# Gathering the first tiles of two batches as columns of 64 rows each, in a ragged-neighbour quantile GNN

**Profiler page.** How to read it: one execution, slowest core, us unless ns; L and a number is a source line. 1 busy time by engine, 2 the same in 40 slices (tenths; PEclk the granted TensorE clock), 3 DMA queues, 4 the chain that set the end, 5 groups by cost and what they waited for, 6 DMA issues and landing times.

```text
span 548.5 us, 9805 instructions
## 1 busy us (share of the span) xinstructions
PE 391.4 (71%) x2985; PEld 233.3 (43%) x2985; DVE 454.6 (83%) x1817; ACT 259.1 (47%) x771; POOL 377.2 (69%) x389
## 2 busy tenths in 40 slices
PE   3594868688006586782989586784798788888886
PEld 0281534445005255271546265272456444564234
DVE  4678989999999978999999978989999869975412
ACT  5734545464315666544318765310318822374441
POOL 6005777777777777777787777777777777777600
PEclk9996886958556689585988789686888678978798
DMA  8984877679411358468125248311126121241102
GB/s 283 291 288 131 196 186 208 186 170 189 102 25 24 26 20 304 123 223 184 25 42 43 24 42 201 64 29 22 25 42 80 26 27 24 45 83 25 24 0 41
DMA packets 56991, 56.11 MB, mean 102 GB/s; under 512 B 41320, under 2 KB 43240, under 8 KB 56936
## 3 DMA queue, kind: packets, MB, share of 16 engines
q1 hardware_dynamic: 29288, 39.96, 22.9%
q0 software_dynamic: 11008, 11.29, 18.5%
q10 hardware_dynamic: 16640, 4.20, 3.5%
HBM read 49.13 MB, written 6.29 MB: 101 GB/s over the span
## 4 chain that ended last, share of the span: by engine, by line
DVE 38%; POOL 23%; PE 20%; issue 10%; ACT 4%; DMA 3%; POOLq 1%; SPq 0%; DVEq 0%; ACTq 0%
POOL arena L592 23%; DVE arena L841 9%; DVE arena L850 7%; PE ps L1323 4%; DVE onehot L646 4%; PE ps L1263 3%; PE ps L1301 2%; ACT arena L1134 2%; DMA adj_ring<-in_adj 2%; PE ps L1345 2%; PE ps L1338 2%; ACT parts L1152 1%; PE ps L1277 1%; DVE top_hot L707 1%; PE ps L1288 1%
## 5 line engine op out<-in xcount | busy, mean ns | idle before, releaser
L592 POOL DMA_INDIRECT arena<-table,nidx x344 | 368.7, 1072 | 140.8 <-issue 104.2
L841 DVE TENSOR_TENSOR arena<-arena 128x128 f32<-128x128 f32 (+1 forms) x416 | 110.4, 310 | 28.9 <-DMA arena<-table,nidx 23.3
L1323 PE MATMUL ps<-arena,ident 128*128 128x128 f32 (+1 forms) x280 | 73.2, 413 | 47.6 <-ACT arena L1134 47.6
L1134 ACT ACTIVATE arena<-arena,wgt 128x64 f32<-128x64 f32 x352 | 85.6, 339 | 43.5 <-DVE arena L850 43.5
L850 DVE TENSOR_TENSOR arena<-arena 128x128 f32<-128x128 f32 (+1 forms) x392 | 103.3, 305 | 1.2
L1323 PEld LDWEIGHTS ps<-arena,ident 128*128 128x128 f32 x280 | 51.9, 243 | 68.6 <-ACT arena L1134 58.3
L1058 ACT ACTIVATE signs<-adj_ring,below 128x1024 f16<-128x1024 f32 x64 | 73.0, 1149 | 6.0 <-DMA adj_ring<-in_adj 5.8
L1338 PE MATMUL ps<-onehot,parts 128*128 128x512 f16 x112 | 38.9, 495 | 22.2 <-DVE onehot L646 9.9
L1251 PE MATMUL ps<-signs,eyes 128*128 128x512 f16 x128 | 51.6, 548 | 0.0
L1159 ACT ACTIVATE o_sb<-ps 128x512 f32<-128x512 f32 x16 | 9.5, 597 | 68.8 <-PE ps L1345 60.1
L1263 PE MATMUL ps<-signs,top_hot 128*128 128x256 f16 x256 | 41.8, 341 | 0.0
(11 more groups left out here) (164 smaller groups left out, 532.9 us busy)
## 6 DMA issues: line engine op xcount, KB each, us to landing
adj_ring<-in_adj SPq DMA_DIRECT2D x64, 512.0 KB
arena<-table,nidx POOLq DMA_INDIRECT x344, 2.9
table<-xh ACTq DMA_DIRECT2D x8, 256.0 KB, 2.7
h_rows<-xh ACTq DMA_DIRECT2D x8, 256.0 KB, 3.4
xr<-in_x SPq DMA_DIRECT2D x8, 256.0 KB, 7.8
out<-yb SPq DMA_DIRECT2D x6, 256.0 KB, 2.6
out<-yb SPq DMA_DIRECT2D x4, 128.0 KB, 2.1
xh<-in_x SPq DMA_DIRECT2D x1, 256.0 KB, 2.9
```

The source lines that it names most:

```text
L592: pool.indirect_dma_start(out=wires(g, k)[:, s, r * len(GROUPS[g]) + i, :], out_offset=None, in_=tables[b][:, :], in_offset=bass.IndirectO ...
L841: mins.append(note(nc.vector.tensor_tensor(G[:, mn, :, :], G[:, sa, :, :], G[:, sb_, :, :], ALU.min)))
L1134: last = act.activation(col, col, ACT.Copy, scale=wgt[:, b % NB, r0 + t, r:r + 1])
L1323: last = nc.tensor.matmul(bank[:, fill:fill + n, :], ident[:, :], G[:, where[r], :, :], start=first and r == 0, stop=False, skip_group_che ...
```

**Timings so far.**

| | before |
|---|---|
| time, median of 3 | 547.93 us |
| profiled execution: time, its span | 550.27 us, 548.5 us |
| VectorE (DVE) busy | 454.6 us, 83% |
| TensorE (PE) busy | 391.4 us, 71% |
| GpSimd (POOL) busy, issue of DMAs between them not counted | 377.2 us, 69% |
| ScalarE (ACT) busy | 259.1 us, 47% |
| granted TensorE clock, mean | 0.798 of full speed |

**Task.**

```python
def layer(x, adj, mask, W1, b1, W2, b2):          # x here: (8, 1024, 64)
    adj_ = where(eye, 1, adj)
    nb = (adj_ > 0) & ~eye;  m = nb.sum(-1);  rank = cumsum(nb, -1) - 1
    skip = where(m > 10, (m + 1) // 2, 1)
    removed = nb & (skip > 1) & mask & ((rank + 1) % skip == 0)
    valid = where(removed | removed.T, 0, adj_) > 0
    # for each node and channel: 0.25, 0.5 and 0.75 quantile over its neighbours, interpolated
    agg = 0.25 * q(x, valid, 0.25) + 0.5 * q(x, valid, 0.5) + 0.25 * q(x, valid, 0.75)
    return (relu((x + agg) @ W1 + b1) @ W2 + b2) * mask

h = relu((x - mean(x)) / sqrt(var(x) + 1e-5))      # over the 64 channels
out = x + layer(h, adj, nodemask, W1, b1, W2, b2)
```

**Patch.** The first tiles (128 rows of highest degree) of the two batches of a group were gathered as two columns of 128 rows with 14 slots each. Now the upper 64 rows of both make one column (class LOW, 14 slots) and the lower 64 rows of both another (class HIGH, 8 slots): 22 gathers instead of 28 for a group, 320 instead of 344 in all. For the odd batch the two halves of the tile lie swapped, so that each batch's rows stand on partitions of their own in both columns; index lists and weights are copied once more for these columns, and after the sums ScalarE puts the four quarters together. In the turn, the narrow products (64 columns of weights) of the two halves of the nodes alternate between the two halves of the array's columns. The sums of squares for the variance of batches 1 to 7 go from VectorE (subtract, square, reduce) to ScalarE (Square with accumulation, 8 for each batch).

```diff
-    CLASSES = [(0, 1, 14, 3), (1, 1, 7, 2), (2, 2, 5, 2), (5, 2, 3, 2), (4, 1, 4, 2), (7, 1, 2, 1)]
+    CLASSES = [(0, 1, 14, 3), (0, 1, 8, 3), (1, 1, 7, 2), (2, 2, 5, 2), (5, 2, 3, 2), (4, 1, 4, 2), (7, 1, 2, 1)]
+    LOW, HIGH = 0, 1
...
-        return slots, spares, nt * len(GROUPS[g])
+        return slots, spares, 1 if k in (LOW, HIGH) else nt * len(GROUPS[g])
+
+    def rows_of(i, k):
+        a = 64 * ((i + k) % 2)
+        return slice(a, a + 64)
...
-    CUTS = {g: (2, 5) for g in range(len(GROUPS))}
-    CUTS[len(GROUPS) - 1] = (1, 2, 3, 4, 5)
+    CUTS = {g: (3, 6) for g in range(len(GROUPS))}
+    CUTS[len(GROUPS) - 1] = (2, 3, 4, 5, 6)
...
             def gather(g, k, i):
                 r0, nt, slots, _ = CLASSES[k]
-                b = GROUPS[g][i]
-                for r in range(nt):
+                for t in range(1 if i is None else nt):
                     for s in range(slots):
+                        if i is None:
+                            to, idx = wires(g, k)[:, s, 0, :], ntop[:, g % 2, k, s:s + 1]
+                        else:
+                            to, idx = wires(g, k)[:, s, 2 * t + i, :], nidx[:, GROUPS[g][i] % NB, r0 + t, s:s + 1]
+                        last = N if i == 0 else 2 * N + 1
                         pool.indirect_dma_start(
-                            out=wires(g, k)[:, s, r * len(GROUPS[g]) + i, :], out_offset=None,
-                            in_=tables[b][:, :],
-                            in_offset=bass.IndirectOffsetOnAxis(ap=nidx[:, b % NB, r0 + r, s:s + 1], axis=0),
-                            bounds_check=N, oob_is_err=False).then_inc(gathered[g, k], 16)
+                            out=to, out_offset=None, in_=tables[g][0:last + 1, :],
+                            in_offset=bass.IndirectOffsetOnAxis(ap=idx, axis=0),
+                            bounds_check=last, oob_is_err=False).then_inc(gathered[g, k], 16)
...
             for g, bs in enumerate(GROUPS):
-                turns = [(k, i) for i in range(len(bs)) for k in range(NK)]
+                whole = [k for k in range(NK) if k not in (LOW, HIGH)]
+                turns = [(LOW, None), (HIGH, None)]
                 if g:
-                    turns.sort()
+                    turns += [(k, i) for k in whole for i in range(2)]
+                else:
+                    turns = [(k, 0) for k in whole] + turns + [(k, 1) for k in whole]
...
             def statistics(b):
...
+                if b >= 1:
+                    note(nc.vector.tensor_scalar(less_mean[:, cut], less_mean[:, cut], -1.0 / C, None, ALU.mult),
+                         mean_ready)
+                    return
                 step(nc.vector.tensor_scalar(less_mean[:, cut], less_mean[:, cut], -1.0 / C, None, ALU.mult))
                 step(nc.vector.tensor_tensor(res[:, :, :], xb, over(less_mean[:, cut], [P, T, C]), ALU.add))
...
+                if group_of[b][1]:
+                    note(nc.vector.tensor_scalar(swap[:, 0, :], posd[:, :], float(N - P + 1), 64.0, ALU.is_ge, ALU.mult))
+                    step(nc.vector.tensor_scalar(swap[:, 1, :], posd[:, :], float(N - P // 2 + 1), 128.0,
+                                                 ALU.is_ge, ALU.mult))
+                    step(nc.vector.tensor_tensor(swap[:, 0, :], swap[:, 0, :], swap[:, 1, :], ALU.subtract))
+                    step(nc.vector.tensor_tensor(posd[:, :], posd[:, :], swap[:, 0, :], ALU.add))
...
+            def square_sums(b):
+                if b == B:
+                    return
+                act.wait_ge(mean_ready, b)
+                for t in range(b * T, (b + 1) * T):
+                    act.activation(squares[:, t % T, :], xh[:, t, :], ACT.Square, bias=less_mean[:, t:t + 1],
+                                   accum_out=var[:, t:t + 1]).then_inc(squared, 1)
...
+                if chunks[g, LOW][0] == c:
+                    act.wait_ge(part_out, 3 * (c + 1))
+                    for i in range(2):
+                        for j in (LOW, HIGH):
+                            rows = rows_of(i, j)
+                            act.activation(parts[rows, GC + i, :], parts[rows, columns[g, j], :],
+                                           ACT.Copy).then_inc(put_together, 1)
...
-            def turn(bank, hot, b, half, tiles, first, ends):
+            def turn(banks, hot, b, tiles, first, ends):
...
                 for n, (r, col) in enumerate(tiles):
-                    last = nc.tensor.matmul(bank[0:C, :], parts[:, col, 2 * C:3 * C], hot[:, r, cols],
-                                            start=False, stop=ends and n == len(tiles) - 1, skip_group_check=True)
-                if ends:
-                    last.then_inc(turned, 1)
+                    for half in range(2):
+                        last = nc.tensor.matmul(narrow[half], parts[:, col, 2 * C:3 * C], hot[:, r, cols[half]],
+                                                start=False, stop=ends and n == len(tiles) - 1, skip_group_check=True)
+                        if ends and n == len(tiles) - 1:
+                            last.then_inc(turned, 1)
```

More of the change, by code:

```diff
@@ L113, in class_shape, with pieces, top_rows @@
         r0, nt, slots, spares = CLASSES[k]
-        return slots, spares, nt * len(GROUPS[g])
-    HALF = max(sum((slots + 1 + spares) * nt for _, nt, slots, spares in CLASSES) * len(bs) for bs in GROUPS) * C
+        return slots, spares, 1 if k in (LOW, HIGH) else nt * len(GROUPS[g])
+    def rows_of(i, k):
+        a = 64 * ((i + k) % 2)
+        return slice(a, a + 64)
+    def pieces(k, i):
+        r0, nt, _, _ = CLASSES[k]
+        if k in (LOW, HIGH):
+            return [(0, 0, rows_of(i, k))]
+        return [(r0 + t, t * 2 + i, slice(0, P)) for t in range(nt)]
+    def top_rows(b):
+        a = 64 * group_of[b][1]
+        return slice(a, a + TOPS)
+    HALF = sum((slots + 1 + spares) * n for slots, spares, n in (class_shape(0, k) for k in range(NK))) * C
     ARENA = 2 * HALF
@@ L149, in quantile_gnn @@
     LATE = len(GROUPS) - 1
-    CODED = 3
+    CODED = 4
     GC = T * max(len(bs) for bs in GROUPS)
@@ L166, in quantile_gnn, with table_row, table_of @@
     adj_t = adj.rearrange("b (t p) j -> p (b t) j", p=P)
-    tables = [nc.dram_tensor(f"table{b}", [N + 1, C], FP32, kind="Internal").ap() for b in range(B)]
+    tables = [nc.dram_tensor(f"table{g}", [2 * (N + 1), C], FP32, kind="Internal").ap() for g in range(len(GROUPS))]
+    def table_row(b, row):
+        return group_of[b][1] * (N + 1) + row
+    def table_of(b, row, n):
+        a = table_row(b, row)
+        return tables[group_of[b][0]][a:a + n, :]
     h_rows = nc.dram_tensor("h_rows", [B * N, C], FP32, kind="Internal").ap()
@@ L206, in quantile_gnn @@
         posd = sb("posd", [P, T], FP32)
+        swap = sb("swap", [P, 2, T], FP32)
         ent = sb("ent", [P, T, SHORT], FP32)
@@ L237, in quantile_gnn @@
         less_mean = sb("less_mean", [P, NT], FP32)
+        squares = sb("squares", [P, T, C], BF16)
+        small = sb("small", [P, 1], FP32)
         var = sb("var", [P, NT], FP32)
@@ L291, in quantile_gnn @@
         g_small = arena[:, g_at + N + P:g_at + N + P + 512]
-        g_rest = arena[:, g_at + N + P + 512:g_at + N + P + 512 + 5 * T * C].rearrange(
-            "p (a t c) -> p a t c", a=5, t=T)
-        g_h, g_agg, g_fin, g_fin2, g_x = [g_rest[:, i, :, :] for i in range(5)]
+        g_rest = arena[:, g_at + N + P + 512:g_at + N + P + 512 + 4 * T * C].rearrange(
+            "p (a t c) -> p a t c", a=4, t=T)
+        g_h, g_agg, g_fin, g_fin2 = [g_rest[:, i, :, :] for i in range(4)]
+        g_x = xr[:, 0, :, :]
         flip_ps = ps[:, 0, :].bitcast(BF16)
@@ L418, in tiles_of @@
         def tiles_of(g, k, i):
-            r0, nt, _, _ = CLASSES[k]
-            nb = len(GROUPS[g])
-            return [(r0 + t, columns[g, k] + t * nb + i) for t in range(nt)]
+            if k in (LOW, HIGH):
+                return [(0, GC + i)] if k == LOW else []
+            return [(r, columns[g, k] + col) for r, col, _ in pieces(k, i)]
         def stores_before(n):
@@ new lines, in _ @@
+                free, there = set(), set()
+                for k, i in turns:
+                    if places[g, k][1] and k not in free:
+                        pool.wait_ge(summed, places[g, k][1])
+                    free.add(k)
+                    for b in bs if i is None else [bs[i]]:
+                        if b not in there:
+                            pool.wait_ge(idx_ready, 3 * (b + 1))
+                            pool.wait_ge(table_stored[b], 16)
+                            pool.wait_ge(pad_out[b], 16)
+                        there.add(b)
@@ L804, in list_sorted @@
                         dve.wait_ge(gathered[old_g, k], 16 * CLASSES[k][2] * class_shape(old_g, k)[2])
-                note(nc.vector.tensor_scalar(nidx[:, b % NB, :, :], lists[:, :, :], -1.0, float(N), ALU.mult, ALU.add),
+                g, i = group_of[b]
+                fill = float(table_row(b, N))
```

(89 more changed lines are left out.)

84 lines of the change are left out of this document (43 added, 41 removed), and 2 rows, old and new, of the table NETWORKS.

**Forecast.** GpSimd's gathers alone would allow 515 us, but VectorE follows only partly: 548 - 23 of waits + 5 of work = 530. TensorE then limits the end and gives back some 3 us: 532 us predicted, range 523 to 541.

**Effect.** Run time went down by 1.6%.

| | before | after |
|---|---|---|
| time, median | 547.93 us (547.56 to 551.47) | 540.97 us (539.21 to 542.22) |
| ratio to before, 95% interval | | 0.984 (0.981 to 0.988) |
| profiled execution: time, span | 550.27 us, 548.5 us | 539.93 us, 537.9 us |
| VectorE busy | 454.6 us | 448.2 us |
| TensorE busy | 391.4 us | 360.6 us |

A forecast was written before the change was run, and what follows sets the result against it.

The forecast's parts named there:

- 24 gathers fewer are 33 us of GpSimd: GpSimd's gather stream: 24 gathers removed at 1.375 us each save 33 us, so its end falls from 519 to about 486.
- VectorE gains 5 us of work and loses 23.3 us of waits: VectorE: some 5 us more work, its 23.3 us of waits for gathered data can go: 548 - 23 + 5 = 530.
- the swap, the split indices and weights: VectorE: swapping rows and the split indices and weights cost about 9 us, against some 16 us of variance taken away.
- 40 - 28 = 12: VectorE's sorts: the new 9-wire sort costs 40 us, the half-as-wide 14-slot sort saves 28 us in all.
- A comparison of 64 elements: VectorE's sorts: estimated at 220 ns, from 422 ns at 256 elements and 288 at 128.
- TensorE gives back some 3 us at the end: End of the kernel: TensorE limits the last sums and turns, which gives back some 3 us of the gain.
- TensorE's work behind 490 us: After 490 us: about 32 us of TensorE work for VectorE's 16.
- The squares fall mostly into ScalarE's idle time: ScalarE: the squares for the variance, about 20 us, fall mostly into its idle time.
- The pairing: TensorE's work after 490 us: paired narrow products, 402 ns each and 112 of them, save perhaps 6 us.
- The way to slower that I named: GpSimd stands 10 us at each of the last two groups, VectorE's narrow sorts cost 285 ns: 551 us; slower: 0.05.

**Why the prediction was right, and where its sum was off.**

I forecast 532 us with a range of 523 to 541; the kernel took 540.97 us (539.21 to 542.22), 0.984 of the time before. The direction and the mechanism held. The gain was 7.0 us by the medians and 8.6 us by the ratio, about half of the 16 us forecast. That the median lies in the range is luck: it is inside by 0.03 us, and two of the four runs are outside.

**The main cause.** Before, the last group waited for its gathers: GpSimd issued 344 of them without a break until 519.0 us, VectorE stood 17.4 us for them in that group, and its last comparison ended at 523.3 us. Now there are 320 gathers, the last is out at 491.6 us, and VectorE waits for none. With 24 gathers put back into the changed kernel these waits were 20.4 us again and the time 1.001 of the time before: the whole gain of 1.6% was gone. The gain is no larger because TensorE and ScalarE stood close behind that limit, and it needed the two other parts as well. With the variance back on VectorE the kernel took 1.006 of the time before, with the narrow products unpaired 1.006. The regrouping alone, with its 320 gathers, was 2.2% slower than the kernel before, and the two other parts alone 0.8% faster. On top of those two parts the regrouping brings the last 0.8% (0.992 to 0.984, intervals just apart).

**"24 gathers fewer are 33 us of GpSimd": right in kind.** The last gather was issued at 491.6 instead of 519.0 us, 27.4 us earlier; a gather and its issue took 1.39 us instead of 1.375 ((491.55 - 46.36) / 320), the first began 0.6 us later, and that accounts for the 5.6 us that are missing.

**"VectorE gains 5 us of work and loses 23.3 us of waits": the sum came out, its terms did not.** The last comparison ended at 503.5 us where 523.3 - 23.3 + 5 = 505 was the sum. The waits for gathered data did go to nothing. But VectorE's work fell by 6.4 us (454.6 to 448.2 busy) where I had it rise by 5. The variance took 16 us away and the swap, the split indices and weights cost 9, as forecast; all comparisons together grew only from 213.7 to 217.1 us, 3.4 us, where I had 40 - 28 = 12. A comparison of 64 elements did last 220 ns, as estimated, but one begins before the last has ended, and it added only 166 ns of busy time (240 at 128 elements), so the new sort cost about 32 us instead of 40. Against that, VectorE's idle time up to its last comparison shrank only from 72.2 to 58.7 us, 13.5 instead of 23.3: waits for other engines and small gaps grew by 9.8 us. The two errors, about 11 and 10 us, cancel by luck. What I also didn't put a price on was how much hung on the variance: with its passes back on VectorE the last group's sums began 12.2 us later and the kernel took 553.4 us, above the 550.8 us of the kernel before on that chip.

**"TensorE gives back some 3 us at the end": the step that failed, by size.** It was 9.2 us: from VectorE's last comparison to the end of the span it is 34.4 us after the change, where it was 25.2. The term that was too small is TensorE's work behind 490 us, which I put at 32 us. In the trace of the kernel before TensorE was busy for 47.3 us between 490 and 548.5 us, and it stands besides between its sums and its turns while ScalarE copies. I had also taken the start of the last group's work to move forward with VectorE. It didn't: the first block of that group's sums began at 477.6 instead of 480.1 us, and from one execution to the next that moment can move by as much (by 3.7 us where an edit acted only behind it). It stands in TensorE's and ScalarE's queues behind the turns and dense layers of the two batches before. Before the change the second of these turns waited for VectorE's one-hot rows and began at 462.4 us; after it the rows were there at 461.1 us, but TensorE and ScalarE were still at the dense layers of the first batch, and the turn began at 463.5. From that block to the end there are 60.3 us of TensorE and ScalarE in turn, in which VectorE isn't missed: with most of the comparisons of its last four classes left out, VectorE ended at 494.9 us, that stretch was 61.0 us and the time the same within its interval (0.985 of the kernel before, 0.978 to 0.993).

**What that stretch is made of.** The paired products save in it: the first turn takes 6.4 us, and 9.0 with the products unpaired; the whole stretch is then 65.0 us. Before the change that turn took 10.7 us, so 2.6 of these 4.3 us are the pairing's. The other 1.7 us, with a clock of 0.73 there before and 0.82 unpaired, weren't taken apart. Two things cost. ScalarE's four copies that put the quarters together let TensorE stand for 1.9 us where it stood 0.5 before. And the first block, with 52 products for 26 ranks instead of 38 for 19, takes 11.4 instead of 9.0 us. These 2.4 us are mostly a matter of the clock: the granted clock in the block was 0.51 after and 0.81 before, and where it was full in both kernels the blocks took 6.96 us (52 products) and 6.60 us (38). Before, the block kept pace with ScalarE's weighings, which ended 0.5 us ahead of it (488.52 and 489.06 us); after, these ended at 485.1 us and TensorE went on until 489.0. Why the clock was lower isn't shown. It was 0.50 to 0.53 in this block of all six kernels with the regrouping, and 0.71 and 0.81 in the two with the first tiles whole, so it may belong to the regrouping.

**"The squares fall mostly into ScalarE's idle time": right.** ScalarE's busy time rose by 20.9 us, and the variance on ScalarE was the better place by 2.1% of the time.

**The pairing.** I took about 6 us from it, in the last stretch alone. By the ratios it is worth 2.2%, 12 us. The profiled executions with and without it differ by 16.0 us of span: 4.7 us in the last stretch and 11.3 us by which the last group's sums start earlier. Part of that is that the turns of the groups before are sooner done; unpaired, VectorE waited 5.2 us for finished batches. How the 11.3 us divide wasn't measured. The Trainium skill, in "TensorEngine Tiling (Array Packing)", section "Theoretical Speedup", gives up to twice the speed where a dimension is at most 64. The trace agrees: with single products at 380 ns either way, the 112 narrow products were busy for 14.0 us paired and 26.1 us unpaired.

**The way to slower that I named** (GpSimd standing for index lists, comparisons at 285 ns) didn't occur: GpSimd waited for no list after the first, its longest gap otherwise was 0.7 us, and a comparison of 64 elements lasted 220 ns.

**What to carry to other kernels.**

When the engine that ends last is relieved, look up what the next engines in line are waiting for at the moment where the gain would have to arrive, and where in their queues that work stands: here the last gather came 27 us earlier, the last group's first sums 2.5 us and the end of the span 10.6 us. Three parts of a change can each be worth about two per cent and together no more than the least of them, as each removes a limit that the others expose; so take them away one at a time from the finished kernel, as well as trying them alone. A part that looks like a side matter (16 us of statistics moved to an engine with room) can be what lets the main one pay. Price a stream of short instructions by its busy time divided by their number, not by the mean duration of one, and before a longer block of products is put down to their number, compare the granted clock in it. A sum that comes out is no proof of its terms: add each of them up in the trace after.

**What the hardware showed that I had not expected.**

- Two narrow float16-by-bfloat16 products with 128 rows and 64 columns of weights, issued one after the other to the two halves of the array's columns, overlap almost wholly: 112 of them with 512 columns each are busy 14.0 us instead of 26.1 us, with the same 380 ns each. No gap shows between them and the full-width products in TensorE's timeline: full-width ones end at 497.48 us and the next narrow ones, of the nodes' own values, begin at 497.40 us (ends are modelled).
- A block of 52 float32 products with 64 moving elements each took 6.96 us at a granted clock of 1.00 and 11.4 us at 0.51.
- VectorE's comparison lasts 220, 288 and 422 ns at 64, 128 and 256 float32 elements in each partition, and in a row of them adds 166, 240 and 389 ns of busy time. Half the width is far from half the price: the 436 comparisons that were 128 wide became 628 that are 64 wide (14 and 8 slots) and cost 104 us, about what they did before.
